# A Mamba-2 layer with a ternary feed-forward block on eight cores: products by half tiles, a later load of w_dt, one softplus step fewer, four one-row products, and a new instruction order

## The chip, the cores and the metric

The kernel runs on the 8 cores of one Trainium2 chip. Each core computes two of the 16 sequences on its own, with no exchange between cores. The time is the device time in microseconds of the slowest core, and lower is better.

## The reference, cut to what matters

```
x = x + layernorm(u + mamba2(u)),   u = layernorm(x)          # attn part
x = x + layernorm(ffn(layernorm(x)))                          # feed-forward part

def mamba2(x):                       # per sequence: 512 rows, 256 channels
    z, xBC, dt = split(x @ in_proj_w.T)                       # 512, 768 and 8 columns
    xBC = silu(conv(xBC, 4 taps) + conv_b)                    # depthwise, causal
    dt = softplus(dt + dt_bias)
    S_t = exp(-dt_t * exp(A_log)) * S_{t-1} + (x_t * dt_t) B_t ;  y_t = S_t C_t
    y = (y + D * x) * silu(z)
    return (y * rsqrt(mean(y*y) + 1e-5) * norm_w) @ out_proj_w.T

def ffn(x):                          # W1, W2 rounded to -1, 0, 1 by their mean magnitude
    return gelu(x @ ternary(W1).T + b1) @ ternary(W2).T + b2
```

The scan over time is done in chunks of 128 rows: a product inside each chunk, and a state S that is carried from chunk to chunk.

## The kernel before, in words

A core has T = 8 tiles of 128 rows, four for each sequence. All work is written by hand as small steps, each with a name and a number, for example ("intra", 3). One list, ORDER, gives the sequence of all steps; each engine runs those steps of the list that belong to it, in the list's order, and waits on semaphores for what it needs. So ORDER sets what stands ahead of what on each engine, and the relative place of steps of two different engines in the list means nothing. DMA loads are issued by SyncE in the order of its code, before any step.

The steps that matter here:

- **conv in** 0 to 14: the products of `u` with the 768 columns of `w_x`, in groups q = 0 to 11 (steps 0 to 2 do the first half of the first three groups ahead, so group q ends in step q + 3). Each group has high and low parts of both factors. ScalarE then computes **tap0** and **tap1** of a group, VectorE the remaining taps (**taps** i, for groups 2i and 2i+1), GpSimd adds tap1, and ScalarE does **silu**.
- **z** t and **z silu** t: the gate, with one PSUM bank pZ, so product t+1 waits for the silu of t.
- **dt in**, **dt copy**, **dt**: the 8 columns of `w_dt`, through pE and pG; **softplus** n is a chain of steps on VectorE, each waiting for the one before, with **softplus exp** (two activations) on ScalarE in the middle; then **step decay**, **sums** and **sum exps**, **log dt**, **head sums**, and **split sums** b, whose eight results (`chl_ready`) feed the mask of decays.
- **w1**, **w2**: the ternary rounding of the two weights on VectorE, two long instructions each.
- **diff** i, **decay** i, **B and G** t, **mix** t: they build in R, for every tile t and each of 8 heads, a matrix 128x128. **intra** t multiplies these with `xtok` (64 columns per head) into the bank pY. It is one fp32 product for each head, and each fp32 product is two matmul instructions in the trace.
- **state**, **inter**, **new state**: the state across tiles. **y**, **gate**, **gateT**, **project**: gating and output projection. **up**, **gelu**, **down**: the feed-forward block.
- **warm**: products of two constant matrices into pE that are not used. Softplus overwrites pE, so it waits for `warm_ps`.

ScalarE must load a function table when it goes from exp and ln (`EXP_LN`) to `SILU` or `GELU` and back; `use(...)` does that, and it costs an `ACT_TABLE_LOAD` (L1026).

Of the kernel before, what the change touches and what calls it, by code (L numbers as in the profile page):

```python
# [8 lines left out]
ALU = mybir.AluOpType  # L9
# [21 lines left out]
SP_STEPS = 16  # L31
WARMS = 8

# [4 lines left out]
    ("a log", 0), ("wdt hi", 0), ("uT hi", 0), ("tap1", 10), ("w hi", 0), ("uT hi", 1), ("tap1", 11),  # L38
    ("ln1 pow", 0), ("ln1 pow", 1), ("w hi", 1), ("w hi", 2), ("warm", 0), ("x state", 7), ("w lo", 0),
    ("scale state", 7), ("scale state", 0), ("scale state", 3), ("w lo", 1), ("tap0", 0), ("tap1", 0), ("tap0", 1),  # L40
# [15 lines left out]
    ("conv in", 3), ("conv in", 4), ("conv in", 5), ("conv in", 6), ("new state", 0), ("warm", 7), ("taps", 4),
    ("inter decay", 1), ("decay", 0), ("y", 0), ("scale state", 4), ("scale state", 1), ("add tap1", 11), ("z", 0),
    ("mix", 1), ("gate", 0), ("taps", 5), ("new state", 1), ("y", 1), ("gate lo", 0), ("diff lhs", 1),
    ("inter decay", 2), ("uT", 2), ("decay", 1), ("decay", 2), ("scale state", 2), ("add tap1", 0), ("B G copy", 0),
    ("add tap1", 1), ("dt in", 0), ("add tap1", 2), ("z silu", 5), ("gate", 1), ("z", 1), ("conv in", 7),  # L60
    ("new state", 7), ("add tap1", 10), ("new state", 2), ("add tap1", 3), ("B G copy", 1), ("tap0", 8), ("mix", 2),
    ("mix", 3), ("gate lo", 1), ("add tap1", 4), ("uT", 3), ("y", 2), ("conv in", 8), ("tap1", 9), ("tap0", 9),
    ("dt in", 1), ("z silu", 6), ("dt", 0), ("decay", 3), ("tap0", 10), ("dt", 1), ("decay", 4), ("inter decay", 3),
    ("abs sums", 0), ("conv in", 9), ("z", 2), ("add tap1", 5), ("conv in", 10), ("z", 3), ("gate mean", 0),
    ("gate", 2), ("conv in", 11), ("x token", 2), ("z", 4), ("z", 5), ("log dt rows", 0), ("skip", 0), ("decay", 5),
    ("xT", 0), ("mix", 4), ("tap0", 11), ("decay", 6), ("sums", 0), ("add tap1", 6), ("attn out", 0), ("xT", 1),
    ("head sums", 0), ("conv in", 12), ("attn stats", 0), ("y", 3), ("B G copy", 2), ("head sums", 1), ("gate", 3),
    ("diff", 0), ("abs sums", 1), ("diff", 1), ("gate lo", 2), ("x token", 3), ("diff rhs", 0), ("gate square", 0),
    ("diff rhs", 1), ("B and G", 0), ("new state", 4), ("diff", 2), ("diff lhs", 2), ("x state", 0), ("silu", 6),
# [1444 lines left out]
```

## Time and profile before

| | us |
|---|---|
| median of 3 runs | 151.03 (150.67 to 152.75) |
| the profiled execution, device time | 151.22 |
| its span on the slowest core (core 5) | 149.4 |
| span of the 8 cores | 147.2 to 149.4 |
| busy on core 5: TensorE / VectorE / ScalarE / GpSimd | 129.1 / 117.4 / 105.4 / 99.8 |
| TensorE weight loads (beside the matmuls) | 109.1 |

Busy time is the time in which an engine had an instruction under way. Matmuls overlap in their pipeline, so what one costs is the distance between the starts of two that follow each other, not its own duration. The span is from the first to the last instruction; the device time has 1.8 us around it.

### The profile page before, as it was taken

How to read it: one execution, taken by the hardware profiler on the slowest of the kernel's cores; microseconds unless marked ns; L12 is line 12 of the kernel's file. 1: busy time of each engine (PE TensorE's matmuls, PEld its weight loads, DVE VectorE, ACT ScalarE, POOL GpSimd, SP SyncE). 2: the span in 40 equal slices, each digit the busy share in tenths (PEclk: the TensorE clock that was granted, in tenths of full speed). 3: DMA queues.
4: the chain of work that ended last, by engine and by line, in shares of the span. 5: the costliest groups of instructions: out<-in, count | busy, mean ns of one | idle time of the engine just before them, and what ended most of it. 6: DMA issues, size and time to landing. Idle time of an engine off the chain costs nothing.

```text
span 149.4 us, 2739 instructions; the slowest of 8 cores (147.2 to 149.4 us)
## 1 busy us (share of the span) xinstructions
PE 129.1 (86%) x825; PEld 109.1 (73%) x825; DVE 117.4 (79%) x257; ACT 105.4 (71%) x200; POOL 99.8 (67%) x129
## 2 busy tenths in 40 slices
PE   0877999999775899999999999999999999699730
PEld 0646858676564678776897898798999999598720
DVE  0354598898987999999798999999978888455952
ACT  2115999999989689899975555873957965946600
POOL 8216995699069279799999999669655767626010
PEclk9999999999999699999999999999999999999998
DMA  2899930000000000000000000000000020200202
GB/s 54 193 275 328 323 156 22 0 2 0 2 2 0 0 0 4 0 0 0 4 0 0 2 7 0 0 0 0 4 0 0 0 75 2 70 0 7 70 0 70
DMA packets 3554, 6.25 MB, mean 42 GB/s; under 512 B 722, under 2 KB 2772, under 8 KB 3284
## 3 DMA queue, kind: packets, MB, share of 16 engines
q1 hardware_dynamic: 3248, 6.04, 12.7%
q8 instruction: 7, 0.11, 0.3%
q10 hardware_dynamic: 292, 0.04, 0.3%
q14 instruction: 7, 0.06, 0.1%
HBM read 5.03 MB, written 1.05 MB: 41 GB/s over the span
## 4 chain that ended last, share of the span: by engine, by line
PE 51%; ACT 16%; issue 12%; DMA 8%; POOL 4%; DVE 4%; SPq 1%; POOLq 1%; DVEq 0%; ACTq 0%
PE pY L1377 9%; DMA wz_f<-w_z 8%; PE pZ L1403 8%; PE pC L1425 6%; PE pT L1230 5%; PE pC L1454 4%; PE pE L1386 4%; PE pG L1366 4%; ACT L1026 3%; ACT xbc L1081 3%; PE pZ L1302 3%; PE pE L1335 3%; ACT acc L1071 3%; PE pC L1267 2%; ACT xbc L1087 2%
## 5 line engine op out<-in xcount | busy, mean ns | idle before, releaser
L1209 ACT ACTIVATE w_f<-pC,colp 128x256 f32<-128x256 f32 x32 | 13.2, 470 | 8.5 <-PE pC L1425 7.1
L753 DVE SCALAR_TENSOR_TENSOR acc<-pC,colp,acc 128x510 f32<-128x510 f32 (+2 forms) x24 | 16.5, 739 | 0.6 <-ACT acc L1071 0.4
L1425 PE MATMUL pC<-wz_hi,w_t 128*128 128x256 f32 x64 | 16.6, 296 | 0.1
L1377 PEld LDWEIGHTS pY<-xtok,R 128*128 128x128 f32 x128 | 15.2, 192 | 1.6 <-issue 1.2
L1425 PE MATMUL pC<-wz_lo,w_t 128*128 128x256 f32 x64 | 15.8, 282 | 0.0
L1377 PE MATMUL pY<-xtok,R 128*128 128x64 f32 x128 | 15.3, 272 | 0.0
L1026 ACT ACT_TABLE_LOAD x10 | 12.8, 1283 | 2.8 <-issue 2.6
L1454 PE MATMUL pC<-w_t,uTh 128*128 128x256 f32 x56 | 13.4, 280 | 0.0
L1454 PE MATMUL pC<-w_t,uTl 128*128 128x256 f32 x56 | 13.3, 278 | 0.0
L1137 ACT ACTIVATE R<-pE 128x512 f32<-128x512 f32 x16 | 9.6, 598 | 5.0 <-PE pE L1335 4.8
L1425 PEld LDWEIGHTS pC<-wz_hi,w_t 128*128 128x128 f32 x64 | 12.2, 190 | 1.2 <-issue 0.7
L599 POOL TENSOR_TENSOR acc<-acc,xbc 128x511 f32<-128x511 f32 x10 | 12.6, 1283 | 0.0
L1425 PEld LDWEIGHTS pC<-wz_lo,w_t 128*128 128x128 f32 x64 | 12.2, 191 | 0.2 <-issue 0.2
L542 POOL TENSOR_TENSOR rsf<-vef,mhalf 128x2 f32<-128x2 f32 x4 | 3.0, 750 | 13.4 <-DVE vef L719 13.4
L970 DVE TENSOR_TENSOR uTl<-w_f,uTh 128x512 fp32r<-128x512 f32 x10 | 8.3, 833 | 3.6 <-ACT uTh L1218 3.5
L658 POOL TENSOR_TENSOR wx_f<-wx_f 128x512 f32<-128x512 f32 x6 | 9.7, 1611 | 2.1 <-DVE wx_f L869 2.1
L877 DVE SCALAR_TENSOR_TENSOR R<-R,bg 128x1024 f32<-128x1024 f32 x8 | 10.0, 1248 | 1.0 <-ACT R L1137 0.8
L644 POOL TENSOR_TENSOR wx_f<-xtok,rowp 128x512 f32<-128x512 f32 x8 | 9.1, 1139 | 2.5 <-ACT xtok L1148 2.5
L1454 PEld LDWEIGHTS pC<-w_t,uTh 128*128 128x128 f32 x56 | 10.5, 188 | 0.2 <-POOL uTl L684 0.2
L1454 PEld LDWEIGHTS pC<-w_t,uTl 128*128 128x128 f32 x56 | 10.5, 188 | 0.1
L1267 PE MATMUL pC<-uTh,wx_hi 128*128 128x512 f32 (+1 forms) x28 | 10.4, 385 | 0.1
L684 POOL TENSOR_TENSOR uTl<-w_f,uTh 128x512 fp32r<-128x512 f32 x6 | 7.7, 1291 | 3.6 <-ACT uTh L1218 3.6
(196 smaller groups left out, 434.7 us busy)
## 6 DMA issues: line engine op xcount, KB each, us to landing
w_f<-w SPq DMA_DIRECT2D x2, 1024.0 KB, 15.8
X<-x SPq DMA_DIRECT2D x4, 256.0 KB, 10.2
out<-acc SPq DMA_DIRECT2D x8, 128.0 KB, 1.7
wx_f<-w_x SPq DMA_DIRECT2D x2, 384.0 KB, 9.9
wz_f<-w_z SPq DMA_DIRECT2D x1, 512.0 KB, 11.8
wout_f<-w_out SPq DMA_DIRECT2D x1, 512.0 KB, 15.4
b2f<-b ACTq DMA_DIRECT2D x2, 1.0 KB
colp<-cols ACTq DMA_DIRECT2D x1, 26.5 KB, 3.3
```

The lines of the kernel that those rows point to most:

```text
L599: nc.gpsimd.tensor_tensor(acc[q % RING][:, 1:L], acc[q % RING][:, 1:L], xbc[q // CH][:, q % CH, 1:L], ALU.add).then_inc(tap1_added, 1)
L658: nc.gpsimd.tensor_tensor(xd[t % J][:], t1[:], xd[t % J][:], ALU.add).then_inc(yx_ready, 1)
L753: nc.vector.scalar_tensor_tensor(acc[q % RING][:, tap:L], conv_bank(q)[:, 0:L - tap], colp[:, w:w + 1], acc[q % RING][:, tap:L], ALU.mult, ...
L877: nc.vector.scalar_tensor_tensor(Rt, Rt, F32_MAX, bg[t % J][:, 1, :].unsqueeze(1).to_broadcast([P, NH, P]), ALU.min, ALU.mult).then_inc(mi ...
L1026: nc.scalar.preload_act_table_set(table)
L1137: nc.scalar.activation(R[:, t % TB, 4 * k:4 * k + 4, :], pE[:].rearrange("p (h t) -> p h t", h=4), ACT.Exp).then_inc(exp_half, 1)
L1209: nc.scalar.activation(hf[q % 2][:, c, :], pF[q % 2][:, c * HALF:(c + 1) * HALF], ACT.Gelu, bias=colp[:, m:m + 1]).then_inc(gelu_ready, 1)
L1267: nc.tensor.matmul(conv_bank(q)[:, half], wx_hi[:, m, c, :], part[:, c, cols], start=first, stop=False)
L1377: last = nc.tensor.matmul(pY[:, cols], R[:, t % TB, h, :], xtok[t % XTOKS][:, cols], start=True, stop=True)
L1403: last = nc.tensor.matmul(pP[:, j * DM:(j + 1) * DM], part[t % J][:, c, :], w[:, c, :], start=(c, k) == (0, 0), stop=(c, k) == (KI - 1, 2))
L1425: last = nc.tensor.matmul(pF[q % 2][:, c2 * HALF:(c2 + 1) * HALF], w1_t[:, c, m * P:(m + 1) * P], part[n % 2][:, c, :], start=(c, k) == (0 ...
L1454: last = nc.tensor.matmul(f_out(n, j), part[:, c, j * P:(j + 1) * P], w2_t[:, c, :], start=False, stop=(c, j) in last_of_bank and part is hl)
```

## The change

There are five parts. (1) SyncE issues the load of `w_dt` after those of `w_x` and `w_z`. (2) Each fp32 product of **intra** is cut in two: rows 0 to 63 and rows 64 to 127 of the output, so the stationary operand is 128x64 and there are 16 products for each tile. (3) The softplus chain has 15 steps: the bias is added in the first step in place of a copy. Step 1 now waits for all products into pE, the new ones too. (4) Behind each of the first four convolution groups TensorE does a product with one contracted row and 256 columns into pE. (5) ORDER is another list.

```
-SP_STEPS = 16
+SP_STEPS = 15
+RESTS = 4
...
             load_x(1)
-            load(wdt_f[:], w_dt, w_ld["wdt"])
             load(wx_f[:, 0:3], w_x[:, 0:3], w_ld["wx0"])
             load(wx_f[:, 3:6], w_x[:, 3:6], w_ld["wx1"])
             load(wz_f[:], w_z, w_ld["wz"])
+            load(wdt_f[:], w_dt, w_ld["wdt"])
...
                     dve.wait_ge(dt_ps, B)
-                    dve.wait_ge(warm_ps, WARMS)
-                    op = nc.vector.tensor_copy(rc, dt_ps_v[:, :, 0, :])
+                    dve.wait_ge(w_ld["rows"], 16)
+                    op = nc.vector.tensor_tensor(rc, dt_ps_v[:, :, 0, :],
+                                                 rowp[:, DTB].unsqueeze(1).to_broadcast([P, T, NH]), ALU.add)
                 elif n == 1:
+                    dve.wait_ge(warm_ps, WARMS + RESTS)
                     op = nc.vector.tensor_tensor(v, dt_ps_v[:, :, 1, :], rc, ALU.add)
                 elif n == 2:
-                    dve.wait_ge(w_ld["rows"], 16)
-                    op = nc.vector.tensor_tensor(v, v, rowp[:, DTB].unsqueeze(1).to_broadcast([P, T, NH]), ALU.add)
-                elif n == 3:
...
                 last.then_inc(conv_ps, 1)
+                if q < RESTS:
+                    after_last_user(pe, pE_users, ("conv in", q + EARLY))
+                    nc.tensor.matmul(pE[:, 0:2 * P], ident[0:1, :], tri[0:1].rearrange("p a t -> p (a t)"),
+                                     start=True, stop=True).then_inc(warm_ps, 1)
...
                 for h in range(NH):
                     cols = slice(h * HD, (h + 1) * HD)
-                    last = nc.tensor.matmul(pY[:, cols], R[:, t % TB, h, :], xtok[t % XTOKS][:, cols],
-                                            start=True, stop=True)
+                    for half in (slice(0, P // 2), slice(P // 2, P)):
+                        last = nc.tensor.matmul(pY[half, cols], R[:, t % TB, h, half], xtok[t % XTOKS][:, cols],
+                                                start=True, stop=True)
                 last.then_inc(intra_ps, 1)
...
-    ("ln1 pow", 0), ("ln1 pow", 1), ("w hi", 1), ("w hi", 2), ("warm", 0), ("x state", 7), ("w lo", 0),
...
+    ("uT lo", 0), ("uT hi", 0), ("ln1 pow", 0), ("a log", 0), ("w hi", 0), ("u", 1), ("scale state", 0),
```

What the new list does is seen best by engine. On ScalarE, from the tap0 and tap1 of group 2 (the acc2 and xbc0 rows) to the exponentials of softplus (L1097, L1099), first before and then of the change:

```order
L1071 ACTIVATE acc2<-pC2,colp 128x512
L1081 ACTIVATE xbc0<-pC2,colp 128x511
L1081 ACTIVATE xbc0<-pY,colp 128x511
L1026 ACT_TABLE_LOAD
L1092 ACTIVATE sz<-pZ 128x512
L1060 CAST uTh<-pT 128x2x256
...
L1071 ACTIVATE acc5<-pC1,colp 128x512
L1026 ACT_TABLE_LOAD
L1097 ACTIVATE pE<-pE 128x64
L1099 ACTIVATE pE<-pE 128x64
L1026 ACT_TABLE_LOAD
L1092 ACTIVATE sz<-pZ 128x512
```

```order
L1081 ACTIVATE xbc0<-pC2,colp 128x511
L1081 ACTIVATE xbc0<-pY,colp 128x511
L1071 ACTIVATE acc2<-pC2,colp 128x512
L1060 CAST uTh<-pT 128x2x256
...
L1071 ACTIVATE acc5<-pC1,colp 128x512
L1081 ACTIVATE xbc0<-pC1,colp 128x511
L1097 ACTIVATE pE<-pE 128x64
L1099 ACTIVATE pE<-pE 128x64
L1026 ACT_TABLE_LOAD
```

The first z silu (sz) and the two table loads around it have gone from this stretch; all z silus now come behind the exponentials. One load comes back later, ahead of decay 0.

On VectorE, behind the second split of sums began (L820, L825), where w2 is the pair L843, L845, the mixing of tile 0 is L877, and acc2 and acc3 are taps 4; before, and of the change:

```order
L831 TENSOR_TENSOR dtdec<-pE,ecum 128x64
L820 CAST xtok2<-pG 128x128
...
L825 SCALAR_TENSOR_TENSOR c_rhs<-xtok2,colp,pG 32x128
L837 TENSOR_SCALAR thr<-pT 128x1
...
L845 SCALAR_TENSOR_TENSOR w2_t<-w2_f,thr,w2_t 128x2048
L877 SCALAR_TENSOR_TENSOR R<-R,bg0 128x1024
L918 COPY S<-pE 128x512
L753 SCALAR_TENSOR_TENSOR acc2<-pC1,colp,acc2 128x510
```

```order
L831 TENSOR_TENSOR dtdec<-pE,ecum 128x64
L837 TENSOR_SCALAR thr<-pT 128x1
...
L845 SCALAR_TENSOR_TENSOR w2_t<-w2_f,thr,w2_t 128x2048
L820 CAST xtok2<-pG 128x128
...
L754 SCALAR_TENSOR_TENSOR acc3<-pC2,colp,acc3 128x509
L877 SCALAR_TENSOR_TENSOR R<-R,bg0 128x1024
L918 COPY S<-pE 128x512
L877 SCALAR_TENSOR_TENSOR R<-R,bg1 128x1024
```

w2 now stands ahead of the second split of sums, and taps 4 ahead of the mixing of tile 0.

On TensorE, from diff 0 (the first pE<-drhs,dlhs) to the first intra (L1377, now L1382); before, and of the change:

```order
L1335 MATMUL pE<-drhs,dlhs 128x512
L1230 MATMUL pG<-ident,xbc0 128x128
L1358 MATMUL pG<-xbc0 128x128
L1335 MATMUL pE<-drhs,dlhs 128x512
L1230 MATMUL pT<-ident,xbc0 128x128 x4
L1267 MATMUL pC0<-uTh,wx_hi 128x512
...
L1302 MATMUL pZ<-wz_hi,uTl 128x512
L1335 MATMUL pE<-drhs,dlhs 128x512
L1366 MATMUL pG<-S,xbc0 128x512
L1377 MATMUL pY<-xtok0,R 128x64 x8
```

```order
L1339 MATMUL pE<-drhs,dlhs 128x512
L1230 MATMUL pG<-ident,xbc 128x128
L1362 MATMUL pG<-xbc 128x128
L1339 MATMUL pE<-drhs,dlhs 128x512
L1391 MATMUL pE<-wout_f,bg 128x512
L1230 MATMUL pT<-ident,xbc 128x128 x4
L1382 MATMUL pY<-xtok,R 64x64 x16
L1370 MATMUL pG<-S,xbc 128x512
```

A convolution group (conv in 13) and z 6 stood between the first B and G (pG) and the first intra; they now stand ahead of that B and G. The transposes xT 3 have moved ahead of intra 0, and inter 1 (pG<-S,xbc) behind it.

## Rows read from the trace of the kernel before

**Rows 1.** The page: busy us, share of the span and instructions of each engine.

```profile
PE 129.1 (86%) x825; PEld 109.1 (73%) x825; DVE 117.4 (79%) x257; ACT 105.4 (71%) x200; POOL 99.8 (67%) x129
```

**Rows 2.** Four windows of core 5: length, then busy us (instructions) of each engine.

```profile
57.20:70.00 12.80, 12.43 (x73) 9.52 (x72) 12.42 (x19) 12.23 (x23) 11.31 (x11) 1.00 0.00 0
70.00:85.00 15.00, 14.99 (x110) 12.84 (x108) 13.66 (x26) 10.93 (x25) 14.31 (x16) 1.00 0.01 2
85.00:100.00 15.00, 15.00 (x111) 13.25 (x111) 14.28 (x31) 9.88 (x21) 12.24 (x14) 1.00 0.01 2
100.00:122.60 22.60, 22.60 (x187) 22.00 (x187) 20.13 (x48) 15.79 (x36) 15.10 (x20) 1.00 0.04 13
```

**Rows 3.** The chain of waits: start us, us, what.

```profile
22.50 1.64 PE pZ L1302 x6
...
49.52 0.45 PE pG L1230
...
51.68 1.51 PE pC L1267 x4
53.19 0.46 PE pC L1285 x2
...
54.84 1.40 PE pZ L1302 x6
...
56.47 0.86 PE pG L1366 x2
57.33 1.73 PE pY L1377 x16
...
59.40 0.92 PE pC L1267 x4
...
61.34 0.44 PE pT L1230 x4
```

**Rows 4.** TensorE's timeline (start us, us, what), then lines L1256 and L1341: min/median/max ns.

```profile
28.51 0.42 PE L1256 MATMUL pG<-ident,xtok 16*128 16x16 f32 x4
...
29.59 0.38 PE L1341 MATMUL pT<-absum,ones 128*128 128x1 f32 x2
...
L1256 PE MATMUL pG<-ident,xtok x8: 208/208/229, 28.5 to 29.4; 16*128 16x16 f32 x8
...
L1341 PE MATMUL pT<-absum,ones x4: 165/250/271, 29.6 to 47.6; 128*128 128x1 f32 x4
```

**Rows 5.** Timeline of VectorE; in brackets the idle time ahead and its releaser.

```profile
19.83 0.82 DVE L730 TENSOR_SCALAR u<-X,mv,rs 128x256 f32<-128x256 f32 x2
20.57 2.70 DVE L753 SCALAR_TENSOR_TENSOR acc<-pC,colp,acc 128x510 f32<-128x510 f32 x4
...
30.37 0.23 DVE L773 TENSOR_TENSOR pE<-pE,rowp 128x64 f32<-128x64 f32 x1
...
44.83 0.28 DVE L820 CAST xtok<-pG 128x128 fp32r<-128x128 f32 x1
...
47.58 0.29 DVE L820 CAST xtok<-pG 128x128 fp32r<-128x128 f32 x1 [0.72 <-PE pG L1323]
...
49.41 0.16 DVE L837 TENSOR_SCALAR thr<-pT 128x1 f32<-128x1 f32 x1
...
51.17 2.35 DVE L845 SCALAR_TENSOR_TENSOR w_t<-w_f,thr,w_t 128x2048 fp32r<-128x2048 f32 x1
53.79 1.23 DVE L877 SCALAR_TENSOR_TENSOR R<-R,bg 128x1024 f32<-128x1024 f32 x1 [0.26 <-POOL bg L651]
...
55.53 2.88 DVE L753 SCALAR_TENSOR_TENSOR acc<-pC,colp,acc 128x510 f32<-128x510 f32 x4
```

**Rows 6.** Timeline of ScalarE, one of the table loads ahead of 49.5 us.

```profile
20.46 1.28 ACT L1026 ACT_TABLE_LOAD   x1
```

**Rows 7.** Core 0, then core 5, 49.4 to 52.8 us; third last column: granted clock.

```profile
49.40:52.80 3.40, 3.40 (x18) 2.33 (x17) 3.36 (x2) 3.04 (x6) 2.14 (x1) 1.00 0.00 0
49.40:52.80 3.40, 3.28 (x12) 2.83 (x13) 3.29 (x5) 2.18 (x4) 1.01 (x1) 0.50 0.00 0
```

More of the change, by code:

```diff
@@ new lines @@
+    ("softplus", 3), ("softplus", 4), ("softplus", 5), ("softplus", 6), ("softplus", 7), ("softplus", 8),
+    ("softplus", 9), ("softplus", 10), ("softplus", 11), ("softplus", 12), ("softplus", 13), ("softplus", 14),
+    ("ln1 pow", 1), ("dt floor", 0), ("step decay", 0), ("w hi", 2), ("w1", 0), ("taps", 3), ("split sums", 0),
+    ("tap0", 0), ("dt decay", 0), ("w2", 0), ("split sums", 1), ("tap1", 11), ("tap1", 0), ("add inter", 0),
+    ("taps", 4), ("tap1", 1), ("uT", 0), ("warm", 5), ("scale state", 3), ("scale state", 4), ("tap0", 1),
@@ new lines @@
+    ("wdt hi", 0), ("tap1", 2), ("tap1", 3), ("w lo", 0), ("w lo", 1), ("mix", 0), ("tap0", 2), ("uT hi", 2),
+    ("dt copy", 0), ("abs sum", 0), ("uT hi", 3), ("tap0", 3), ("tap1", 4), ("new state", 0), ("ln1 pow", 2),
+    ("wdt lo", 0), ("tap0", 4), ("mix", 1), ("dt copy", 1), ("y", 0), ("tap0", 5), ("inter decay", 1), ("gate", 0),
+    ("scale state", 1), ("taps", 5), ("tap1", 5), ("new state", 1), ("softplus exp", 0), ("silu", 0), ("y", 1),
+    ("new state", 7), ("z silu", 0), ("tap0", 6), ("w lo", 2), ("gate lo", 0), ("gate", 1), ("silu", 1),
@@ new lines @@
+    ("inter decay", 2), ("inter", 0), ("scale state", 2), ("new state", 2), ("warm", 6), ("mix", 2), ("wout hi", 0),
+    ("warm", 7), ("uT", 1), ("conv in", 0), ("conv in", 1), ("z silu", 1), ("abs sum", 1), ("gate lo", 1),
+    ("z silu", 2), ("b2", 0), ("y", 2), ("add tap1", 11), ("tap1", 6), ("x state", 7), ("log dt", 0),
+    ("conv in", 2), ("conv in", 3), ("conv in", 4), ("ln1 pow", 3), ("tap1", 7), ("conv in", 5), ("x state", 3),
+    ("sum exps", 0), ("tap0", 7), ("store", 0), ("mask", 0), ("z silu", 3), ("silu", 2), ("conv in", 6),
@@ new lines @@
+    ("state", 7), ("conv in", 13), ("diff", 0), ("z silu", 6), ("ln2 stats", 0), ("z", 6), ("x token", 3),
+    ("decay", 4), ("diff", 1), ("wout lo", 0), ("xT", 1), ("tap0", 11), ("gate lo", 4), ("B and G", 0), ("diff", 2),
+    ("decay", 5), ("decay", 6), ("xT", 2), ("log dt rows", 0), ("B and G", 1), ("add tap1", 5), ("B G copy", 2),
+    ("gate hi", 0), ("store", 3), ("diff", 3), ("y", 5), ("silu", 6), ("silu", 7), ("add tap1", 6),
+    ("gate mean", 1), ("state", 0), ("silu", 8), ("xT", 3), ("intra", 0), ("store", 5), ("inter", 1), ("z silu", 7),
@@ new lines @@
+    ("silu", 9), ("diff", 4), ("conv in", 14), ("B and G", 2), ("silu", 10), ("diff rhs", 0), ("diff rhs", 1),
+    ("diff", 5), ("gate", 5), ("diff lhs", 2), ("gateT", 0), ("chunk decay", 0), ("new state", 5), ("diff", 6),
+    ("attn out", 1), ("silu", 11), ("gate hi", 1), ("B G copy", 3), ("intra", 1), ("decay", 7), ("B G copy", 4),
+    ("gate lo", 5), ("mix", 6), ("state", 1), ("skip", 0), ("z", 7), ("inter", 2), ("gate square", 0), ("state", 2),
+    ("B and G", 3), ("gateT", 1), ("u2T lo", 0), ("x token", 4), ("project", 0), ("diff", 7), ("B and G", 4),
@@ L116 @@
+    ("hidden lo", 6), ("attn pow", 3), ("hidden lo", 8), ("ffn pow", 1), ("ln2 pow", 3), ("hidden lo", 10),
+    ("ffn pow", 2), ("down", 14), ("down", 15), ("ffn stats", 3), ("ffn pow", 3), ("ffn out", 3), ("residual", 3),
+    ("gelu", 15),
 ]
@@ L1095, in softplus_exp @@
                 use(EXP_LN)
-                act.wait_ge(sp_step, 3)
+                act.wait_ge(sp_step, 2)
                 nc.scalar.activation(sp[:, 1], sp[:, 0], ACT.Abs).then_inc(sp_abs, 1)
```

141 lines of the change are left out of this document (58 added, 83 removed), and 3 rows, old and new, of the table ORDER.

## The prediction

> **What bounds the kernel now.** I read first the busy shares, then the windows by stage, then the chain of waits, and last the timelines of the engines where the change moves something. The shares [rows 1] say only that TensorE is the busiest. The windows say where it binds: from 57.2 to 122.6 us it is busy for 65.02 of 65.4 us [rows 2], and the chain [rows 3] runs over its instructions one behind the other there. So every microsecond taken from TensorE in that stretch counts, until the next engine is full. That engine is VectorE: 12.42 + 13.66 + 14.28 + 20.13 = 60.49 of 65.4 us, which leaves 4.9 us idle, part of it the small gaps between instructions. Before 49.5 us the chain lies on ScalarE, with table loads of 1.28 us in it [rows 6], and then on VectorE, which reaches the split of sums at 44.83 [rows 5]; the first product that needs both splits starts at 49.52 [rows 3]. Behind 122.6 the order on TensorE is the same in both kernels, and so is the tail.
>
> **Later w_dt.** The change takes one DMA issue from ahead of w_x and w_z on SyncE's queue, and x of the second sequence stays behind all four as before. ScalarE can then start the copy of the first transposes earlier, and the first taps perhaps some tenths. Neither reaches far: the next batch of u is normalised at its old time, since its x lands when it did, and everything from there is counted below. ScalarE loads one more table in its first ten microseconds, since that copy now stands ahead of a log, but it waits for w_x there. I take 0; bounds 0 and 0.4 gained.
>
> **One-row products.** An fp32 product of 512 columns, two instructions (L1366), takes 0.86 us [rows 3], so one of 256 columns takes 0.43 and four take 1.7 us of TensorE. Queued behind them are groups 1 to 3 of the convolution, which end up to 1.3 us later, and for those wait tap1 and tap0 of groups 2 and 3 on ScalarE. But z 0 and its table load (1.28) have gone from that stretch, and the copy of the third transposes, which ScalarE does behind the taps, waits for u, which VectorE ends at 19.83 + 0.82 = 20.65 [rows 5], anyway. So 1.3 us of lateness is covered by 1.28 + 0.5 of work that has left. I take 0; without that cover it would be 0.7. The new wait of softplus 1 on them ends near 20 us, ten microseconds ahead of its turn: 0.
>
> **Softplus.** One step of 0.23 [rows 5] plus the gap, 0.26 us, on VectorE's chain. Its exponentials now find the table loaded, so no load of 1.28 [rows 6] stands in front of them; but taps 2 cover that wait on VectorE in both kernels, so only the 0.26 counts.
>
> **New order, up to the first intra.** Conv in 7 had z 1 ahead of it, which ended at 22.50 + 1.64 = 24.14 [rows 3]; now it can start when taps 0 are done, at 20.57 + 2.70 = 23.27 [rows 5]. The third pair of transposes and the rest of VectorE's chain come 0.87 earlier. Together with softplus the first split of sums moves from 44.83 to 43.7. Then the change costs something: w2 now stands ahead of the second split. The stretch of w2 is from 49.41 to 51.17 + 2.35 = 53.52, 4.1 us [rows 5]; both splits with dt decay take 49.41 - 44.83 less an idle 0.72, 3.86 us. So the second split ends at 43.7 + 3.86 + 4.1 = 51.6, and the first B and G starts there and not at 49.52: 2.1 later. But conv in 13 (1.51 + 0.46 = 1.97) and z 6 (1.40) [rows 3] are then behind us. From the first B and G to the end of intra 0 it was 59.06 - 49.52 = 9.54; now 9.54 - 1.97 - 1.40 - 0.86 (inter 1 goes behind) + 0.44 (xT 3 comes ahead) = 5.75. Beyond that, what is left of it ran partly at the low clock, which cost conv in 13 1.51 - 0.92 = 0.59 [rows 3]; without it the stretch is up to 0.6 shorter. TensorE alone would end it at 51.6 + 5.2 to 5.75 = 56.8 to 57.3. VectorE asks for its own: 51.6 + 2.88 (taps 4) + 1.23 (mix 0) = 55.7, and intra 0 of 1.73 ends at 57.4. I take that, 1.66 earlier than 59.06, and inter 1 for xT 3 is 0.42 still owed: **1.2 us gained** on TensorE, with bounds of 0 (a wait on ScalarE, which has a table load ahead of decay 0 and another two ahead of decay 4) and 2.2.
>
> **The clock.** On core 5 the granted clock is 0.50 from 49.4 to 52.8 [rows 7], that is 1.2 in place of 2.4 GHz, after a stretch in which TensorE had waited for the splits; another core in the same window has 1.00. Whether it falls again can't be read; in the sum it makes no difference, since VectorE's 55.7 ends later than TensorE's either way, and up to 0.6 in the bounds.
>
> **Half tiles, the term that decides.** An intra is 16 instructions in 1.73 us, 0.108 each [rows 3]. What sets that pace is the weight load and not the stream of 64 columns: two matmuls with a single moving column each are also 0.38 - 0.27 = 0.11 apart [rows 4], while 512 columns of fp32 stream in 0.43 (half of 0.86 [rows 3]), so 64 take 0.054. With 64 stationary columns in place of 128, a load is half as long, 0.054, and there are 32 of them. No row of the trace has a stationary operand of fewer than 128 columns, so I bound it. If the two halves load and stream side by side, an intra takes 0.87, and 8 of them save 6.9. If they go one behind the other with load under stream, it is 32 x 0.054 = 1.73, no gain; the closest pace seen for such short work is 4 transposes of 16 columns in 0.42 with an own length of 0.21, 0.07 each [rows 4], and 32 x 0.07 is 2.24, or 4.1 lost over 8 tiles. If load and stream of a half can't overlap at all, 32 x 0.108 = 3.46, 13.8 lost. I take the side-by-side case with some tenths for going in and out, 1.1 each, and 8 x 0.63 = **5.0 gained** on TensorE; nothing in the rows is nearer to it than to the second case, and the choice leans on the halves going to different output partitions and thus to different columns of the array.
>
> **The sum.** TensorE: 1.2 + 5.0 = 6.2. VectorE can't follow that far. It comes to the stretch after 57.2 ahead by 55.53 + 2.88 = 58.4 less 51.6 + 2.88 + 1.23 + 0.6 (new state) = 56.3, that is 2.1, less 1.0 for b2, which was done at 25 us and is now inside: 1.1. Its 4.9 us idle are spread over 124 instructions as gaps and waits, and I take half of them as removable, 2.4 (bounds 1 and 4.9). So the kernel gains 1.1 + 2.4 = **3.5 us**. The profiled execution took 151.22; 151.22 - 3.5 = 147.7. It stands 0.2 above the median of the runs, so I say 147.5.
>
> **The rivals.**
> *(a) Halves side by side* (forecast): 147.5, between 151.03 - 1.1 - 4.9 = 145.0 (all of VectorE's idle time taken) and 151.03 - 1.1 - 1 = 148.9.
> *(b) Halves one behind the other.* The load path is shared, so twice the instructions at half the length gain nothing. For it: 0.108 is a load-bound pace. Against it: nothing in the rows. Loss between 0 and 4.1, less the 1.2 of the order: 151.03 - 1.2 + 1 = 150.8, between 149.8 and 153.9.
> *(c) Slower: a half's load doesn't overlap the stream of the half before it.* Place: all 8 intras; price: up to 32 x 0.108 - 1.73 = 1.73 each. It decides from the point where an intra costs more than 1.73 + 4.2/8 = 2.26, a pace of 0.071 for each of the 32; then it is over 2% slower. At full price 151.03 - 1.2 + 13.8 = 163.6, at a third 154.4. Against it: in the trace load and stream of 128 columns do overlap (0.108 is less than 0.108 + 0.054). The skill, in "TensorE: Matmul & The Clock Gate", part on packing small matmuls, says that a weight load overlaps matmuls in flight only when the row group differs, and both halves here have all rows: by that page this rival would hold, though the same rows speak against it.
> *(d) The order backfires* at w2 ahead of the second split, and the halves bring little: ScalarE's or VectorE's chain ends later than I worked out by 1 to 3 us: 150 to 153.
>
> **Chances.** (a) 0.48, (b) 0.30, (c) 0.12, (d) 0.10. 2% of 151.03 is 3.0 us, about what a measurement of this kernel can tell from no change. Of (a) some 0.40 lies below 148.0, and of (d) 0.01. (b) lies within 2% but for 0.02, (d) has 0.03 slower. So: faster 0.41, within 2% 0.42, slower 0.17. Range: from 145.6 (nearly all of (a)) up over (b) and most of (d) to 152.6; it leaves out (c), some of (d) and little below. The likeliest case's own range stands beside it, 145.0 to 148.9.
>
> **What the profile after would show.** Intra: 32 instructions in about 1.0 us if right, 1.7 to 2.2 under (b), over 2.3 under (c). Intra 0 ends near 57 us; the second split of sums ends near 51.6; between 57 and 120 VectorE is busy for over 95% and TensorE has gaps, most often before products that wait for VectorE. No idle time on ScalarE at 19 to 21 us longer than 1 us. If TensorE still has no gaps there though the intras are short, my cap was wrong and the time lies lower. If the first split isn't near 43.7, the order's term was wrong.

## The result and the profile after

The changed kernel takes 150.31 us (median of 20 runs, 149.90 to 153.10) against 150.96 of the kernel before, run beside it: ratio 0.9953, 95% interval 0.9935 to 0.9971. It is 0.7 us faster where 3.5 were forecast. The time lies in the range, inside 2%, but not where the forecast put it.

On some chips some cores of most of these kernels, the one before too, run at a mean granted clock of 0.82 to 0.83 ("low" below) and 10 to 14 us longer, so "undisturbed cores" are those with a mean granted clock above 0.93, and spans of kernels are compared on them.

The page of the changed kernel, the row of busy us, share of the span and instructions of each engine (to [rows 1]):

```profile
PE 128.3 (85%) x961; PEld 104.0 (69%) x961; DVE 120.6 (80%) x256; ACT 107.1 (71%) x201; POOL 97.6 (65%) x129
```

On that execution's slowest core, core 0, the granted clock was 0.50 from 14 to 17 us, behind a microsecond in which TensorE stood, so the rest is read on core 7 (span 148.4, clock 0.995). Its windows, with the columns of [rows 2]:

```profile
57.20:70.00 12.80, 12.09 (x104) 7.75 (x103) 12.70 (x19) 12.07 (x21) 10.80 (x11) 1.00 0.00 0
70.00:85.00 15.00, 13.88 (x146) 10.00 (x147) 14.69 (x26) 11.39 (x25) 12.13 (x14) 1.00 0.01 3
85.00:100.00 15.00, 14.62 (x163) 12.34 (x158) 14.05 (x29) 9.59 (x21) 11.00 (x13) 1.00 0.01 2
100.00:122.60 22.60, 22.60 (x208) 21.86 (x207) 19.74 (x52) 17.23 (x39) 15.78 (x23) 1.00 0.04 13
```

TensorE now has gaps up to 100 us, 2.2 us in sum, where it had 0.4 [rows 2]; VectorE is busy for 27.39 of the first 27.8 us. Over the whole 65.4 us it is busy for 61.17, that is 93.5% where over 95% was forecast: its idle time went from 4.9 to 4.2 us. The chain of waits of core 7 (start us, us, what), in the head and around the fifth intra product (to [rows 3]):

```profile
14.75 0.53 PE pC L1285 x2
15.28 0.62 PE pE L1290 x2
15.90 0.67 PE pC L1267 x4
16.57 0.46 PE pC L1285 x2
17.04 0.62 PE pE L1290 x2
...
82.54 0.69 DVE wx_lo L899
...
83.37 0.63 PE pT L1230 x4
84.00 0.40 PE pE L1339
84.40 1.08 PE pY L1382 x32
85.48 0.26 PE pG L1230
```

An intra product is 1.08 us and not 1.73: the half-tile term, 1.1, came out right. But the one-row products (L1290) stand in the chain, the first three with 0.62 each, which the forecast held to be covered. The forecast's own sign against it is there too: ScalarE stands idle for over 1 us between 19 and 21 us, waiting for the end of group 3 (core 7; in brackets the idle time ahead and its releaser):

```profile
21.05 0.69 ACT L1081 ACTIVATE xbc<-pY,colp 128x511 f32<-128x511 f32 x1 [1.53 <-PE pY L1285]
```

VectorE's timeline (to [rows 5]):

```profile
43.95 0.28 DVE L820 CAST xtok<-pG 128x128 fp32r<-128x128 f32 x1
...
45.91 0.15 DVE L837 TENSOR_SCALAR thr<-pT 128x1 f32<-128x1 f32 x1
...
48.26 2.35 DVE L845 SCALAR_TENSOR_TENSOR w_t<-w_f,thr,w_t 128x2048 fp32r<-128x2048 f32 x1
50.53 0.28 DVE L820 CAST xtok<-pG 128x128 fp32r<-128x128 f32 x1
...
51.96 0.35 DVE L825 SCALAR_TENSOR_TENSOR c_rhs<-xtok,colp,pG 32x128 fp32r<-32x128 f32 x1
52.35 2.71 DVE L754 SCALAR_TENSOR_TENSOR acc<-pC,colp,acc 128x510 f32<-128x510 f32 x4
54.98 1.45 DVE L877 SCALAR_TENSOR_TENSOR R<-R,bg 128x1024 f32<-128x1024 f32 x1
...
57.60 2.06 DVE L877 SCALAR_TENSOR_TENSOR R<-R,bg 128x1024 f32<-128x1024 f32 x1
...
74.39 2.48 DVE L877 SCALAR_TENSOR_TENSOR R<-R,bg 128x1024 f32<-128x1024 f32 x1
```

The second split ends at 52.3 (forecast 51.6), the first starts at 43.95 (forecast 43.7). That the first agrees is luck, as "Where the time went" shows: the order brings it much earlier and the one-row products bring it back. Two of the mixes (L877) take 2.06 and 2.48 us where the one of before took 1.23 [rows 5].

### The profile page after: what moved, and what is told of

The parts are those of the page before. It is cut to its first block, busy times and chain, and to the rows that moved or that the text cites. A ratio compares the mean times of both kernels' runs of the same rounds, so it can differ in the third digit from the quotient of the medians.

```text
span 151.2 us, 3011 instructions; the slowest of 8 cores (147.0 to 151.2 us)
## 1 busy us (share of the span) xinstructions
PE 128.3 (85%) x961; PEld 104.0 (69%) x961; DVE 120.6 (80%) x256; ACT 107.1 (71%) x201; POOL 97.6 (65%) x129
## 4 chain that ended last, share of the span: by engine, by line
PE 43%; DVE 17%; issue 16%; ACT 12%; DMA 6%; POOL 3%; DVEq 1%; POOLq 1%; SPq 0%; ACTq 0%
PE pC L1430 7%; PE pZ L1408 6%; DMA X<-x 6%; PE pC L1459 5%; PE pC L1267 5%; PE pT L1230 5%; DVE R L877 3%; PE pZ L1306 3%; PE pY L1382 3%; DVE u L731 3%; ACT L1026 2%; DVE acc L754 2%; ACT acc L1071 2%; PE pC L1285 2%; ACT xbc L1081 2%
## 5 line engine op out<-in xcount | busy, mean ns | idle before, releaser
L1459 PE MATMUL pC<-w_t,uTh 128*128 128x256 f32 x56 | 13.9, 286 | 0.0
L659 POOL TENSOR_TENSOR wx_f<-wx_f 128x512 f32<-128x512 f32 x6 | 8.9, 1491 | 5.8 <-DVE wx_f L869 5.6
L877 DVE SCALAR_TENSOR_TENSOR R<-R,bg 128x1024 f32<-128x1024 f32 x8 | 12.4, 1545 | 0.0
L645 POOL TENSOR_TENSOR wx_f<-xtok,rowp 128x512 f32<-128x512 f32 x8 | 10.3, 1294 | 2.9 <-DVE pY L886 1.9
L1267 PE MATMUL pC<-uTh,wx_hi 128*128 128x512 f32 (+1 forms) x28 | 11.1, 400 | 0.0
L1267 PE MATMUL pC<-uTl,wx_hi 128*128 128x512 f32 (+1 forms) x28 | 10.4, 374 | 0.0
L543 POOL TENSOR_TENSOR rs<-ve,mhalf 128x2 f32<-128x2 f32 x8 | 5.6, 698 | 7.0 <-DVE ve L720 6.9
L1408 PE MATMUL pZ<-wout_hi,wx_hi 128*128 128x256 f32 x32 | 9.7, 304 | 0.0
L1382 PE MATMUL pY<-xtok,R 128*64 128x64 f32 x256 | 9.2, 225 | 0.4 <-DVE R L877 0.4
## 6 DMA issues: line engine op xcount, KB each, us to landing
colp<-cols ACTq DMA_DIRECT2D x1, 26.5 KB, 2.8
```

The costliest lines, as they stand in the source:

```text
L645: nc.gpsimd.tensor_tensor(by_head(xd[t % J][:]), by_head(xtok[t % XTOKS][:]), per_head(rowp[:, DSK]), ALU.mult).then_inc(xd_ready, 1)
L877: nc.vector.scalar_tensor_tensor(Rt, Rt, F32_MAX, bg[t % J][:, 1, :].unsqueeze(1).to_broadcast([P, NH, P]), ALU.min, ALU.mult).then_inc(mi ...
L1267: nc.tensor.matmul(conv_bank(q)[:, half], wx_hi[:, m, c, :], part[:, c, cols], start=first, stop=False)
L1382: last = nc.tensor.matmul(pY[half, cols], R[:, t % TB, h, half], xtok[t % XTOKS][:, cols], start=True, stop=True)
L1408: last = nc.tensor.matmul(pP[:, j * DM:(j + 1) * DM], part[t % J][:, c, :], w[:, c, :], start=(c, k) == (0, 0), stop=(c, k) == (KI - 1, 2))
L1459: last = nc.tensor.matmul(f_out(n, j), part[:, c, j * P:(j + 1) * P], w2_t[:, c, :], start=False, stop=(c, j) in last_of_bank and part is hl)
```

## Experiments: the parts one by one in the old order

Two theories stood at the start. A: VectorE takes back what the halves free on TensorE. B: the halves are worth nearly all they save, and the new order gives it back.

**Halves only.** Before, with the inner loop of the change:

```
-  last = nc.tensor.matmul(pY[:, cols], R[:, t % TB, h, :], xtok[..][:, cols], ...)
+  for half in (slice(0, P // 2), slice(P // 2, P)):
+      last = nc.tensor.matmul(pY[half, cols], R[:, t % TB, h, half], xtok[..][:, cols], ...)
```

> The kernel before with the intra product in halves and nothing else changed. Theory A (VectorE has the stretch of the token blocks and takes back most of what the shorter intra blocks free on TensorE): 150.0 to 150.8, ratio 0.994 to 0.999, with the intra block at 1.1 us. Theory B (the halves are worth nearly what TensorE saves, and the new order gives it back): 146.5 to 148.3, ratio 0.970 to 0.983.

Measured: 150.79 against 151.25, ratio 0.9958 [0.992, 0.9996]; undisturbed spans 147.8 against 148.7. Theory A holds here: 5.2 us less work on TensorE (eight intra products, 0.65 us each) bring 0.9. The windows of its core 7:

```profile
57.20:70.00 12.80, 11.84 (x110) 8.50 (x111) 12.78 (x20) 11.87 (x23) 12.16 (x11) 1.00 0.00 1
70.00:85.00 15.00, 14.34 (x160) 10.86 (x159) 14.04 (x26) 10.91 (x25) 14.51 (x16) 1.00 0.01 3
```

VectorE is busy for 12.78 of the first 12.80 us, while TensorE has gaps of 1.0 us: VectorE is the bound there.

**Order only.** Before, with the new list of steps (and `("softplus", 15)` put behind `("softplus", 14)`, since its softplus has 16).

> The kernel before in the new order of steps, whole intra products, no one-row products, sixteen-step softplus, w_dt loaded where it was. Theory A (the order neither gains nor loses more than 1 us by itself; its loss ahead of the first intra product, 1.3 us, is met by a gain behind the last): 150.0 to 151.9, ratio 0.994 to 1.006. Theory B (the order costs what the halves gain): 152.5 to 154.5, ratio 1.010 to 1.023, since it has w2 ahead of the second split of the sums and no halves to pay for it.

Measured: 154.75, ratio 1.0214 [1.0178, 1.025]. That is B's number, but not by B's mechanism. The waits of its core 0 from 25 to 38 us (engine, line, waited for: us, times, longest), and its windows from 30 to 40 us:

```profile
PE pZ L1300 <- ACT sz L1090: 4.1, 2, 3.3
...
ACT pE L1095 <- DVE pE L771: 2.7, 1, 2.7
```

```profile
30.00:35.00 5.00, 2.30 (x6) 1.45 (x6) 4.25 (x20) 4.65 (x7) 1.91 (x3) 0.83 0.00 0
35.00:40.00 5.00, 4.22 (x13) 3.45 (x13) 4.96 (x2) 3.65 (x5) 2.12 (x1) 0.50 0.01 2
```

The old softplus adds its bias in its third step (L771). The new list puts four taps (2.7 us) ahead of the third step. So ScalarE stands 2.7 us before the exponentials with the silu of z behind them, TensorE stands behind that, and its granted clock falls to 0.50. In the changed kernel the bias is in the first step, and the exponentials wait only for the second, ahead of those taps. How much that costs, a later run shows: order only and "no products, w_dt early" below differ ahead of intra 0 in the softplus alone. Their first softplus steps start together, at 26.4 us (core 0) and 26.5 (core 2), and intra 0 starts at 57.6 and 53.8 (medians of undisturbed cores, on two chips). So in this order the shorter softplus is worth 3.7 us and not 0.26.

**All but order.** The changed kernel in the old list of steps.

> The changed kernel in the order of the kernel before (without the sixteenth step of the softplus). Theory A: within 0.6 us of the changed kernel, 149.7 to 150.9, ratio to the kernel before 0.992 to 0.999. Theory B: 146.3 to 148.2, ratio 0.969 to 0.981. The gap to the run with halves only is what w_dt, the softplus and the one-row products cost or gain together in the old order: 0 to -0.3 us if the one-row products are covered, +1 us or more if they are on the path.

Measured: 164.66, ratio 1.0775 [1.0719, 1.0831], undisturbed spans 159.9. Neither theory had it. The waits of core 1 from 5 to 25 us:

```profile
ACT wdt L1030 <- DMA wdt_f<-w_dt: 5.8, 1, 5.8
```

In the old order the copy of w_dt is ScalarE's second step, ahead of the copies of the transposed u. Loaded behind w_x and w_z it comes late, and ScalarE waits 5.8 us with all of the head queued behind it. In the new order ten steps stand ahead of it, and the later load costs nothing (below). The wait is a part of the 9.9 us by which intra 0 starts later here than with the one-row products only (69.0 against 59.1); what makes the rest was not taken apart.

**One-row products only.** Before, with `RESTS = 4` and the product behind the first four groups.

> The kernel before with the one-row product behind each of the first four convolution groups and nothing else. If the products lie in time that TensorE has free behind the fourth group: 150.8 to 151.4, ratio 0.999 to 1.003. If they push the fourth group and with it the taps and the softplus: 0.43 us each, 1.7 together, so 152.2 to 152.9, ratio 1.008 to 1.013.

Measured: 153.80, ratio 1.0152 [1.0116, 1.0187]; spans 151.4 against 148.7. They cost 2.7 us, more than the 1.7 of the uncovered case above, where the prediction took 0. This is the step of the prediction that failed.

## Experiments: one part taken out of the changed kernel

**No one-row products.**

```
-RESTS = 4
+RESTS = 0
```

> The changed kernel without the four one-row products. In the old order they cost 1.5% (153.80 against 151.25) and moved the splits of the sums 3 us later. If they cost the same here: 147.8 to 149.3, ratio 0.978 to 0.988. If in the new order they stand in gaps of TensorE, or hold its granted clock up in the stretch behind them: 150.0 to 152.5, ratio 0.993 to 1.010, and the granted clock of the cores, 0.989 to 0.996 in the changed kernel, falls towards 0.97.

Measured: 158.11. In 48 of 56 core executions the mean granted clock was 0.82 to 0.83 and the span 154.7 (median); the eight others had 0.97 to 1.00 and 144.7. So both answers came at once: without the products the kernel is 3.3 us shorter than the changed one (148.0), and nearly always falls into the low clock. (The expectation on the other chip, below, says 45 and eleven; it is 48 and eight.)

**Whole tiles.** The changed kernel with the old inner loop.

> The changed kernel with the intra product in whole tiles. Theory A (the halves are worth what they were in the old order, 0.4%): 150.6 to 151.4, ratio 0.997 to 1.002. Theory B (in the new order TensorE is nearer to the bound behind intra block 3, so that the halves are worth most of the 5 us that TensorE saves): 153.3 to 155.3, ratio 1.015 to 1.028.

Measured, over the three of seven executions without a low core: 153.66, ratio 1.0163 [1.0028, 1.0298]; undisturbed spans 151.2 against 148.0. Theory B: in the new order the halves are worth 3.2 us, in the old one 0.9.

**w_dt early.** `load(wdt_f[:], w_dt, ...)` back ahead of w_x.

> The changed kernel with w_dt loaded ahead of w_x again. In the old order the later load stopped ScalarE at its second step and cost 6 to 8%. In the new order that step stands behind ten others. If w_dt's place is worth nothing here: 150.0 to 150.7, ratio 0.993 to 0.997. If the earlier w_x is what lets the new order start earlier: 0.4 to 1.0 us slower than the changed kernel, 150.7 to 151.3, ratio 0.997 to 1.001.

Measured: undisturbed spans 148.0, as with the later load, and the one run without a low clock 149.99. Its place is worth nothing in the new order, as forecast. But six of the seven executions had low cores, 16 of 56, with all four one-row products in the kernel: on this chip they make the fall rarer (it is 48 of 56 without them) and don't prevent it.

**w2 late.** `("w2", 0)` behind `("split sums", 1)`, and `("head sums", 1)` straight behind `("head sums", 0)` on TensorE.

> The changed kernel with w2's five instructions behind the second split of the sums (and the second head sums ahead of the first transposes on TensorE, which else would wait for one another). Theory A (the 2.1 us of w2 are on the path to the first intra product, since the second split starts 8.0 us behind the first where it was 4.3 us): intra 0 1.5 to 2.5 us earlier, 148.3 to 149.8, ratio 0.981 to 0.991. Theory B (VectorE is full up to intra 3, so an earlier split only moves its wait): 149.8 to 151.0, ratio 0.991 to 0.999.

Measured: undisturbed spans 151.1, 3.1 us longer; the runs without a low clock give 1.0162 [1.002, 1.0303]. Both theories missed. Intra 0 starts at 60.3 (median of the profiled execution's high-clock cores) and not at 57.2. The waits of core 1, 40 to 60 us:

```profile
ACT sz L1091 <- PE pZ L1305: 3.0, 1, 3.0
PE pG L1325 <- DVE c_rhs L824: 3.0, 1, 3.0
```

TensorE stands 3.0 us at the second head sums, which I had moved ahead, and z and a convolution group come that much later. The second split itself ends 4.2 us earlier than in the changed kernel (48.1 against 52.3), so its end is not what sets the start of intra 0 here. What w2's place alone costs stays open, since it could not be moved without the second edit.

## Experiments: what the one-row product is

**No products, again, on another chip.** The next three kernels, with fewer, with shorter and without products, ran on this chip too.

> The changed kernel without the four one-row products, once more, because in the run before most cores (45 of 56) had a granted clock of 0.83 over the span while the eleven others had 0.98 to 0.99 and spans of 143.8 to 147.9, median 144.6, where the changed kernel's are 147.9. Theory A (the products are a price on the path, 0.85 us each and some 3 us together, and the low clock was that chip's): 146.8 to 148.0, ratio 0.972 to 0.981, every core near 144.6. Theory B (the products are what keeps the granted clock from falling to 0.81 at 16 us): most cores at 154 to 155 again, 157 to 158, ratio 1.03 to 1.05.

Measured: 158.14, ratio 1.0457 [1.0392, 1.0522]; 26 of 40 at the low clock with 154.7, the others 144.6. Not a matter of the first chip.

**Two products** (`RESTS = 2`).

> The changed kernel with one-row products behind the first two groups alone. Undisturbed cores: half of the 3 us comes back, spans 146.0 to 146.8, so 148.6 to 149.3, ratio 0.984 to 0.990 if the clock holds. If the products are what holds the clock, some cores fall to 0.83 and 155 to 157, and the time is 157 or more.

Measured: 149.08, ratio 0.9848 [0.977, 0.9926]; undisturbed spans 146.8, six of 40 low, in two of five executions. Somewhat under half of the price comes back (1.2 of 3.4 us), and the clock mostly holds.

**Four short ones.**

```
- nc.tensor.matmul(pE[:, 0:2 * P], ident[0:1, :], tri[0:1].rearrange("p a t -> p (a t)"), ...)
+ nc.tensor.matmul(pE[:, 0:P // 2], ident[0:1, :], tri[0:1, 0, 0:P // 2], ...)
```

> The changed kernel with its four one-row products 64 columns wide, not 256. If their price is columns (about 0.43 us each for 256) plus what they break between two groups (0.4 us each): 0.3 us each comes back, spans 146.3 to 147.0, so 148.9 to 149.6, ratio 0.986 to 0.991. If the clock falls to 0.81 at 16 us without the full pause, the cores that fall are at 156 or more.

Measured: 148.81, ratio 0.9836 [0.9784, 0.9888]; undisturbed spans 146.4, two of 40 low.

**No products, w_dt early.**

> The changed kernel without one-row products and with w_dt loaded ahead of w_x. Against the run without the products alone: nothing, within 0.3 us on cores of one clock, if w_dt's place is free in the new order; 0.5 to 1.5 us longer if, without the products, w_x is the next thing that is late at the first convolution groups.

Measured: 156.98, ratio 1.0416 [1.0324, 1.0508]; undisturbed spans 144.6, low ones 154.9, both as without the edit. The load's place is free in this order.

**Products over all rows.** The four products with `ident[:]` and `tri[:]`, 128 rows.

> The changed kernel with the four products over all 128 rows (128 by 128 against 256 columns), not one row. Same length, 0.62 us each, and the same place. Theory A (one working row leaves the array nearly at rest, and that is what holds the clock): most cores fall to 0.83 and some 158 us, time 160 to 163, ratio 1.06 to 1.08. Theory B (what holds it is the time between the convolution groups, whatever the array does): 150.0 to 150.9 on undisturbed cores, ratio 0.993 to 0.999.

Measured: 158.93 (median of 11), for seven of the eleven executions had low cores; undisturbed spans 146.4, 18 of 88 core executions low, where the kernel before beside it had 12 of 168. Both theories missed a part. Most cores hold the clock though all rows work, so idle rows aren't needed for it; but it holds less well than with one-row products on the same chip (2 of 40, none of 32 and 4 of 88 low in the next three runs), so they may be a part of it. And the price isn't the same: four full products cost 1.8 us (146.4 against 144.6), four of the change 3.4. The timelines of TensorE (start us, us) from the end of the first group on, in the changed kernel (core 1), with short (core 0), with full (core 0), and without products (core 6 of the first run):

```profile
14.23 0.63 PE L1285 MATMUL pC<-uTh,wx_lo 128*128 128x512 f32 x2
14.79 0.69 PE L1290 MATMUL pE<-tri,ident 1*128 1x256 f32 x2
15.41 0.39 PE L1267 MATMUL pC<-uTh,wx_hi 128*128 128x256 f32 x1
```

```profile
14.60 0.69 PE L1285 MATMUL pC<-uTh,wx_lo 128*128 128x512 f32 x2
15.22 0.43 PE L1290 MATMUL pE<-tri,ident 1*128 1x64 f32 x2
15.58 0.39 PE L1267 MATMUL pC<-uTh,wx_hi 128*128 128x256 f32 x1
```

```profile
14.66 0.62 PE L1285 MATMUL pC<-uTh,wx_lo 128*128 128x512 f32 x2
15.12 0.59 PE L1290 MATMUL pE<-tri,ident 128*128 128x256 f32 x2
15.36 0.47 PE L1267 MATMUL pC<-uTh,wx_hi 128*128 128x256 f32 x1
```

```profile
14.63 0.63 PE L1285 MATMUL pC<-uTh,wx_lo 128*128 128x512 f32 x2
15.10 0.28 PE L1267 MATMUL pC<-uTh,wx_hi 128*128 128x256 f32 x1
```

From the last matmuls of a group to the next group it is 0.47 us without a product, 0.70 with a full one, 0.98 with a short one-row one and 1.18 with the one-row product of the change. Behind any of them the group's own first step takes 0.1 to 0.2 more. Over a whole period of groups (from one product to the next, 14.79 to 16.55 in the changed kernel; group to group 0.91 to 0.93 without) a one-row product costs some 0.85 us of TensorE, a short one 0.59 and a full one 0.46, where I had taken 0.43. The 0.43 is right for a full product, then, and 0.4 more comes with the one-row shape. The one-row product starts 0.56 to 0.62 us behind the group's last pair, where a full one starts 0.46 behind it, and the next group starts later behind it, even behind one of 64 columns (0.36 us, 0.24 behind a full one): as if the loads on both sides of it could not go under matmuls of the other shape. That reading was not tried by itself.

**Two short, one short, and short ones with whole tiles.** The four short products' kernel with `RESTS = 2`, with `RESTS = 1`, and with the old inner loop of the intra product. All three ran on the chip of the full products.

> One-row products 64 columns wide behind the first two groups alone. By the short products' price (1.5 us for four of them over none, from 144.6 to 146.35 for undisturbed cores): 145.5, so 147.9 to 148.6, ratio 0.979 to 0.985, if the clock holds; if two short ones are too little, more than a third of the cores at 155 to 157.

Measured: 148.09, ratio 0.9768 [0.9692, 0.9843]; undisturbed spans 145.5, two of 40 low.

> One one-row product, 64 columns wide, behind the first group alone. If the clock holds: spans of 145.0, 147.5 to 148.1, ratio 0.976 to 0.982. If it is too little: cores at 0.83 as often as without any (26 of 40), 157 to 159, ratio 1.03 to 1.05.

Measured: 148.46, ratio 0.9779 [0.9708, 0.9849]; spans 144.9, none of 32 low.

> Four short products and whole tiles in the intra product. The halves' worth in the new order by itself: undisturbed cores went from 151.0 to 147.9 with the full products, so 3.1 us; the same here gives spans of 149.5 and 151.7 to 152.6, ratio 1.003 to 1.010. If the halves are worth less when the head is shorter: 150.3 to 151.6.

Measured: 152.07, ratio 1.0038 [1.0001, 1.0075]; undisturbed spans 149.7 against 146.4 with halves. The halves are worth 3.3 us at this head too. Four of 88 are low.

**One short product beside none, on one chip.** The kernels with `RESTS = 1` and 64 columns, and with `RESTS = 0`. Only this pair says whether the product or the chip holds the clock.

> One one-row product of 64 columns, beside the kernel without any on the same chip. If the one product is enough: nearly all cores at a granted clock near 0.99 with spans near 144.9, time 147.2 to 148.5, ratio 0.975 to 0.984, while the kernel without any falls. If the chip decided: as many cores at 0.83 as in the kernel without.

> The changed kernel without one-row products, beside the one with a single short one. If the missing product is what lets the clock fall: more than half of the cores at 0.83 and 154.7, time 156.8 to 158.2, ratio 1.03 to 1.05, as on two other chips. If it was those chips: cores at 144.6, time near 147.4, ratio 0.976.

Measured: one short product 147.56 us, ratio 0.9793 [0.9738, 0.9849], none of 40 core executions low, undisturbed median span 145.1. None: 157.24, 24 of 40 low. So the product makes the difference, and not the chip. Over all runs, each of the 21 executions without a product had low cores, and none of the nine with one short product. One short product was not tried on the chip of "w_dt early", where even the four of the change did not keep six of seven executions free of low cores. The kernel with one short product is 3.5 us faster than the one before; that this is the figure of the forecast is chance, as its parts are others. The cores of the kernel without products:

```profile
core 0: 144.0 us, clock 0.989
core 1: 144.8 us, clock 0.993
core 2: 154.9 us, clock 0.829
core 3: 154.9 us, clock 0.829
core 4: 154.4 us, clock 0.825
```

Its core 2 from 16 to 19 us, by the third last column, and then from 25 to 60:

```profile
16.00:17.00 1.00, 1.00 (x8) 0.87 (x7) 0.93 (x3) 1.00 (x3) 0.83 (x2) 1.00 1.10 360
17.00:18.00 1.00, 1.00 (x6) 0.82 (x5) 0.96 (x5) 1.00 (x4) 0.11 (x1) 0.87 0.91 311
18.00:19.00 1.00, 1.00 (x8) 0.85 (x6) 1.00 (x3) 0.86 (x2) 0.94 (x2) 0.81 0.77 303
...
25.00:60.00 35.00, 32.60 (x166) 25.35 (x166) 32.31 (x60) 32.72 (x54) 25.26 (x28) 0.81 0.00 1
```

The clock falls to 0.81 between 17 and 18 us, after a stretch in which TensorE had no gap, while the loads still come in at over 300 GB/s and all engines work; and it stays there to the end. Neither level of [rows 7] (0.50 and 1.00) is this one. But none of this tells a core that falls from one that does not. Core 0 of the same execution, at 1.00 throughout:

```profile
17.00:18.00 1.00, 1.00 (x8) 0.82 (x8) 1.00 (x3) 1.00 (x4) 0.78 (x2) 1.00 1.02 344
```

What the record shows beside that is that cores fall by twos: in every execution on record, of each of the pairs 0 and 1, 2 and 3, 4 and 5, 6 and 7 either both were low or neither (111 pairs low, none split).

## Where the time went, and why the prediction was wrong

Medians in us over the undisturbed cores of the profiled executions, from the traces (the third column from the start of intra 0 to the start of intra 7, the fourth from there to the end of the last down product):

| kernel | intra 0 starts | intra 0 to 7 | intra 7 to last down | span |
|---|---|---|---|---|
| before | 56.1 | 48.7 | 37.4 | 148.5 |
| before, halves only | 56.4 | 47.6 | 37.3 | 148.1 |
| before, one-row products only | 59.1 | 48.7 | 37.3 | 151.3 |
| changed, whole tiles | 56.8 | 51.0 | 36.9 | 150.9 |
| changed | 57.2 | 48.4 | 36.3 | 148.1 |
| changed, one short product | 53.9 | 48.4 | 36.3 | 144.8 |
| changed, no products (last run) | 53.0 | 48.4 | 36.3 | 144.2 |

Read from these with the spans of all runs: the new order with the softplus and w_dt that it relies on gains 2.5 to 3 us up to intra 0, loses 2.3 from intra 0 to 7 (51.0 against 48.7, both with whole tiles) and gains 0.5 behind (36.9 against 37.4); the halves gain 3.2; the one-row products cost 3.4 (148.0 against 144.6). In sum 0.5 to 1.0 us gained; the spans say 0.6.

- **One-row products: wrong, and the step that sank the forecast.** "I take 0; without that cover it would be 0.7." They cost 3.4 us here and 2.7 in the old order; for the 0.7 the prediction gives no working. Two things failed. The size: a product is 0.85 us of TensorE and not 0.43, and three of them stand ahead of the end of group 3, which is some 2.5 us and not 1.3. And the cover: 2.5 is more than the 1.28 + 0.5 that left ScalarE. ScalarE stands idle for 1.53 us until group 3 ends, and only then does its taps and the copy of the next transposes, so the chain of the changed kernel runs over three of the products and from group 3 to ScalarE. What makes the rest of the 3.4 us was not followed. Without the products the undisturbed spans are 144.6, 4.0 us under the 148.6 of before, where the forecast said 3.5 for the whole change. That these are near each other is luck, as the next points show.
- **Half tiles: right.** 1.08 us each for 1.1 forecast; 5.2 us less on TensorE for 5.0. Rivals (b) and (c) are out. Of TensorE Tiling as the Trainium skill has it ("TensorEngine Tiling (Array Packing)", Key Properties and Theoretical Speedup), the trace agrees with the parallel tiles and with the bound: 1.73 to 1.08 is a factor of 1.6, under the 2 of the page. The 0.2 us over the 0.87 of the side-by-side case would fit a drain at entry and exit, but no run separates that. The Trainium skill's page "TensorE: Matmul & The Clock Gate", on packing small matmuls, would have a weight load overlap only when the row group differs; here both halves have all rows, and a pair of them comes every 0.07 us (1.08 / 16), a whole tile every 0.108: the trace disagrees with that sentence.
- **VectorE as cap: right in kind, wrong in its amount.** From 57.2 to 85 VectorE is busy 27.39 of 27.8 us and the halves give 3.2 of 5.2. But the forecast had VectorE close 2.4 of its 4.9 us of idle time, and it closed 0.7; and of the 3.5 us it had 1.7 ahead of intra 0 and the rest behind, where the stretch from intra 0 to 7 gave 0.3 (48.7 to 48.4) and the part behind, taken as unchanged, 1.1, of which 0.65 is intra 7 itself. I had missed that the new order makes VectorE's part there longer: intra 0 to 3 takes 23.0 us, 20.9 before. b2 takes 1.3 of it (72.34 to 73.63 in VectorE's timeline, where the forecast had 1.0); the slower mixes are likely another part.
- **New order, up to intra 0: right in sign, too small.** The forecast had intra 0 start 1.66 us earlier (1.2 gained, after 0.42 that is owed behind it). Without products it starts 3.1 earlier (53.0 against 56.1), with one short one 2.2; with the products of the change it is 1.1 later. The first split of sums is where the size was wrong. The forecast moved it from 44.83 to 43.7. Without products it starts at 39.6 to 40.5 (three runs, medians) where the kernel before has 43.9, some 4 us earlier and not 1.1, and the four products bring it back to 43.9. Which part of the order brings the 4 us was not tried. That w2 holds up the second split is right: 8.4 us from the start of the first to the end of the second, 4.6 before. From the end of the second split to intra 0 it is 5.0 us, 7.7 before.
- **Later w_dt: right** at 0, twice. It is 0 only in the new order.
- **Softplus: 0.26 was the wrong size and the wrong reason.** Its wait was held to be covered by taps 2 in both kernels. In this order the 16 steps leave ScalarE standing 2.7 us behind those very taps, and intra 0 starts 3.7 us later.
- **The clock: no term, wrong.** I asked only whether the fall at 49 us comes again. It is not seen on core 7 after, but what the products also do, that they keep cores from 0.81, was in no rival.
- **Rival (d)** named the right sign for the loss, at the wrong place: it had w2 ahead of the second split.

What stays open: how one product that costs 0.6 us of TensorE at 14 us keeps the clock of the next 130, and why cores fall by twos. The product was not tried at another place, nor was an idle gap in its stead, so it is not shown whether its work, its one-row shape or the time it takes does it.

## To carry to other kernels

A filler product is priced by the time from its neighbour ahead to its neighbour behind, not by its columns, and above all where its shape differs from theirs. Try a guard against a clock fall at its smallest first: on the two chips where it ran, one short product kept 72 of 72 core executions from the low clock, for about a seventh of the price of the four long ones (0.5 against 3.4 us). Where a change has an order and edits that the order relies on, run them together too: the halves, the order and the later load each gave, alone in the old or new order, a value that does not hold for the whole.

## What the runs showed that I had not expected

- Two 64-column halves of one fp32 tile, to different output partitions, run beside one another: 32 matmuls in 1.08 us against 16 of 128 columns in 1.73.
- A one-row fp32 product of 256 columns holds the next group off for 0.62 us from its own start, one of 64 columns for 0.36, and one over all 128 rows for 0.24 (timelines above). Less of the array at work took longer.
- The mix on VectorE, 1.2 us as a rule, took 2.06 and 2.48 in places with GpSimd at work beside it, and GpSimd's skip step (L645) took 2.02 once and 1.03 at another time. GpSimd's timeline of core 7:

```profile
57.54 1.03 POOL L645 TENSOR_TENSOR wx_f<-xtok,rowp 128x512 f32<-128x512 f32 x1
...
70.70 2.02 POOL L645 TENSOR_TENSOR wx_f<-xtok,rowp 128x512 f32<-128x512 f32 x1
```

The one at 70.70 lies beside the mix that starts at 70.30. That one slows the other was not tried by itself; over the eight mixes it is 2.4 us of VectorE (eight at a mean of 1.55 us against eight at 1.25).
